# A recommendation tower on one core: which fields are fetched by product instead of by gather, and the order of the stages around them

### Which function is being tuned?

```python
e = jnp.stack([tbl_0[ids[:, 0]], ..., tbl_25[ids[:, 25]]], axis=1)      # 512 x 26 x 128
combined = jnp.concatenate([dense[:, None, :], e], axis=1)              # 27 vectors a sample
interactions = jnp.einsum('bfd,bgd->bfg', combined, combined)
iu, ju = jnp.triu_indices(27, k=1)                                      # 351 pairs a sample
z = jnp.concatenate([dense, interactions[:, iu, ju], dense], axis=1)    # 607 wide
h = jnp.maximum(z @ W_top1 + b_top1, 0.0)                               # 607 x 512
h = jnp.maximum(h @ W_top2 + b_top2, 0.0)                               # 512 x 256
y = h @ W_top3                                                          # 256 x 1
```

### Which lines change?

Fields 6, 2, 3 and 7 join the picked ones, the last three with tables of 1,250 rows (10 matmuls instead of 8 for each part), so 12 fields are picked and 14 gathered; gathers fall from 75 to 63 (tile 0 keeps 21, tiles 1 to 3 have 14 each instead of 18). The late fields are 0, 1, 4 and 5. The ids for picking are 16-bit and carry only the picked fields. Still six fields are picked before tile 0's products; the six others come after them, with tile 1's turns and tile 0's layers put between them, and `vecT` of tile 1 receives the picked fields in two portions (`SPREADS`). The moves of `z` into `packed` are issued from the queues of SyncE and ScalarE in every tile, where only the last tile did so. In tiles 2 and 3 the fill is 20 and 16 transposes for a tile instead of 20, 24 and 24; layer 1 and layer 2 of the tile before come earlier, layer 2 ahead of the last tile's products. In the last tile the dense part of layer 1 comes before the late products, and those have 16 columns a side instead of 4.

```diff
 SHARE = 125
 RING = 28
 WARM_UP = 45
-FILL = [20, 24, 24]
+FILL = [20, 16]
 BEFORE = 6
-PICKED_FIRST, PICKED_LATER = [8, 17, 18, 20, 25], [11, 13, 14]
+PICKED_FIRST, PICKED_LATER = [8, 17, 18, 20, 25], [6, 11, 13, 14, 2, 3, 7]
 PICKED = PICKED_FIRST + PICKED_LATER
 NP, NF = len(PICKED), len(PICKED_FIRST)
-ACT_LOTS = [0, 2, 2, 2, 1, 1, 1, 2]
-LATE = [0, 1, 2, 3]
+ACT_LOTS = [0, 2, 2, 2, 2, 2, 2, 2, 2, 2, 2, 2]
+SPREADS = [(0, 1 + NF), (0, 9), (9, 1 + NP)]
+LATE = [0, 1, 4, 5]
 REST = [f for f in range(FIELDS) if f not in PICKED + LATE]
 NL = len(LATE)
+LATE_COLS = 16
 ORDER = [f + 1 for f in LATE] + [0] + [f + 1 for f in PICKED + REST]
@@ -52,9 +55,10 @@
 REST_GROUPS = cut(NL + 1 + NP, NV)
 LATE_GROUP = range(0, NL)
-GROUPS = ([(0, g) for g in REST_GROUPS + cut(NL + 1 + NF, NL + 1 + NP) + [LATE_GROUP]]
+FIRST_GROUPS = REST_GROUPS + cut(NL + 1 + NF, NL + 1 + NP) + [LATE_GROUP]
+GROUPS = ([(0, g) for g in FIRST_GROUPS]
           + [(t, g) for t in range(1, TILES) for g in REST_GROUPS + [LATE_GROUP]])
-NG0, NG = len(REST_GROUPS) + 2, len(REST_GROUPS) + 1
+NG0, NG = len(FIRST_GROUPS), len(REST_GROUPS) + 1
 SEQUENCE = [(n, t, v) for n, (t, group) in enumerate(GROUPS) for v in group]
 GATHER_OF = {(t, v): k for k, (n, t, v) in enumerate(SEQUENCE)}
 FIRST_TURNS = [[], [0], [1], [2, 3], [4], []]
...
         idx = sb("idx", [TB, TILES, FIELDS], i32)
-        idb = sb("idb", [128, 2, BATCH], i32)
...
         last_h1p = [h1p[:, 0:HALF], bank(0, 0)[:, 0:HALF]]
         last_h1Tp = [h1Tp[:, 0:C1 // 2, :], bank(1, 0)[:, 0:HALF].rearrange("p (a b) -> p a b", b=TB)]
         last_h2p = turned[0][:, 0:N2 // TB, :].rearrange("p a b -> p (a b)")
-        late_gram = bank(1, 1)[:, 0:Q * SIDE * NL].rearrange("p (k c) -> p k c", c=SIDE * NL)
+        late_gram = gram[1][:, :, :].rearrange("p a (b c) -> p (a b) c", c=SIDE * LATE_COLS)
         ids_in = sem("ids_in")
         idb_in = [sem(f"idb_in{k}") for k in range(2)]
...
@@ -239,12 +249,21 @@
         def parts(c):
             return slice(c[0], c[-1] + 1)
-        def move_block(queue, t, n):
-
-            c, r, j0, j1 = BLOCKS[n]
+        def move_blocks(queue, t, blocks):
+
+            queue.wait_ge(z_dve, GRAMS * (t + 1))
+            queue.wait_ge(z_act, GRAMS * (t + 1))
+            if t == 0:
+                queue.wait_ge(pads_zero, 2)
+            else:
+
+                queue.wait_ge(phi_ready, t)
+                queue.wait_ge(plo_ready, t)
             skip = NL if t == LAST else 0
-            queue.dma_start(packed[r:r + block_rows(j0, j1), c, :],
-                            z[j0 + 1 - skip:NV - skip, j0 - skip:j1 - skip, :]).then_inc(packed_in, 16)
+            for n in blocks:
+                c, r, j0, j1 = BLOCKS[n]
+                queue.dma_start(packed[r:r + block_rows(j0, j1), c, :],
+                                z[j0 + 1 - skip:NV - skip, j0 - skip:j1 - skip, :]).then_inc(packed_in, 16)
         @block.sync
         def _(sp):
...
@@ -283,37 +301,34 @@
             load_ids(3)
             load_table(3)
             sp.dma_start(w1d[:, :, :], w1_dense.rearrange("(c p) n -> p c n", p=D)).then_inc(w1d_in, 16)
-            load_ids(4)
-            load_table(4)
-            load_w1p(0)
-            load_ids(5)
-            load_table(5)
-            load_w1p(1)
-            for m in range(6, NP):
+            for m in (4, 5, 6):
                 load_ids(m)
                 load_table(m)
+            load_w1p(0)
+            load_ids(7)
+            load_table(7)
+            load_w1p(1)
+            move_blocks(sp, 0, SP_BLOCKS)
+            load_ids(8)
+            load_table(8)
             sp.dma_start(w2s[:, :, :], w2.rearrange("(c p) n -> p c n", p=128)).then_inc(small_in, 16)
+            for m in range(9, NP):
+                load_ids(m)
+                load_table(m)
             sp.dma_start(b2s[:, :], b2.to_broadcast([128, N2])).then_inc(small_in, 16)
             sp.dma_start(w3s[:, :], w3.to_broadcast([128, N2])).then_inc(small_in, 16)
-            for t in range(TILES):
-                sp.wait_ge(z_dve, GRAMS * (t + 1))
-                sp.wait_ge(z_act, GRAMS * (t + 1))
-                if t == 0:
-                    sp.wait_ge(pads_zero, 2)
-                else:
-
-                    sp.wait_ge(phi_ready, t)
-                    sp.wait_ge(plo_ready, t)
-                for n in SP_LAST if t == LAST else range(len(BLOCKS)):
-                    move_block(sp, t, n)
+            for t in range(1, TILES):
+                move_blocks(sp, t, SP_BLOCKS)
             sp.wait_ge(y_ready, TILES)
             sp.dma_start(out, y[:, :]).then_inc(stored, 16)
             sp.wait_ge(stored, 16)
...
@@ -409,7 +424,7 @@
                         few = quad(k)[:, s:s + SIDE, :]
                         last = nc.tensor.matmul(late_gram[s * Q:s * Q + ROWS, k, :],
                                                 few.rearrange("p s v -> p (s v)")[:, 0:ROWS],
-                                                few[:, :, 0:NL], start=True, stop=True)
+                                                few[:, :, 0:LATE_COLS], start=True, stop=True)
                 last.then_inc(gram_done, 1)
             def dense_part(acc, cols):
...
                     dense_part(last_h1p[half], cols[half])
+
+            def last_layers():
+
+                early, late = range(1, CHUNKS), range(0, 1)
                 pe.wait_ge(phi_ready, TILES)
                 for half in range(2):
                     upper_part(last_h1p[half], cols[half], early)
@@ -514,35 +533,46 @@
             pe.wait_ge(spread, 1)
             products(0)
             for m in range(BEFORE, NP):
-
-                pe.wait_ge(z_dve, m - BEFORE + 1)
-                pe.wait_ge(z_act, m - BEFORE + 1)
+                if m - BEFORE < GRAMS:
+
+                    pe.wait_ge(z_dve, m - BEFORE + 1)
+                    pe.wait_ge(z_act, m - BEFORE + 1)
                 pick(m)
-                turn(1, m - BEFORE)
+                if m == 6:
+                    turn(1, 0)
+                if m == 7:
+                    turn(1, 1)
+                if m == 8:
+                    layer1(0)
+                if m == 9:
+                    turn(1, 2)
+                    turn_hidden(0)
+                if m == 10:
+                    turn(1, 3)
+            layer2(0)
             for t in range(TILES - 1):
                 if t > 0:
                     stay_warm(FILL[0])
                     turn(t + 1, 0)
                     stay_warm(FILL[1])
+                    layer1(t)
                     turn(t + 1, 1)
-                    stay_warm(FILL[2])
-                turn(t + 1, 2)
-                layer1(t)
-                turn(t + 1, 3)
-                turn_hidden(t)
+                    turn_hidden(t)
+                    turn(t + 1, 2)
+                    layer2(t)
                 if t + 1 == LAST:
                     copied(group_no(LAST, NG - 1))
-                    pe.wait_ge(spread, TILES)
+                    pe.wait_ge(spread, len(SPREADS) + LAST - 1)
                     products(LAST, first=NL)
-                    layer2(t)
                     turn(LAST, NG - 1)
+                    last_dense()
                     copied(len(GROUPS))
                     late_products()
                 else:
-                    layer2(t)
-                    turn(t + 1, 4)
+                    if t > 0:
+                        turn(t + 1, NG - 1)
                     copied(group_no(t + 1, NG))
-                    pe.wait_ge(spread, t + 2)
+                    pe.wait_ge(spread, len(SPREADS) + t)
                     products(t + 1)
             last_layers()
...
@@ -670,30 +700,42 @@
             table_rest(6)
             mark(7)
             table_rest(7)
-            for t in range(TILES - 1):
+            group_copy(1, 0)
+            mark(8)
+            table_rest(8)
+            group_copy(1, 1)
+            w1_rest(0)
+            w1_rest(1)
+            packed_rest(1)
+            mark(9)
+            table_rest(9)
+            mark(10)
+            table_rest(10)
+            dense_rest(1)
+            group_copy(1, 2)
+            mark(11)
+            table_rest(11)
+            group_copy(1, 3)
+            output(0)
+            gram_copy(1)
+            for t in range(1, TILES - 1):
                 group_copy(t + 1, 0)
-                if t == 0:
-                    w1_rest(0)
+                packed_rest(t + 1)
                 group_copy(t + 1, 1)
-                if t == 0:
-                    w1_rest(1)
-                packed_rest(t + 1)
+                dense_rest(t + 1)
                 group_copy(t + 1, 2)
-                dense_rest(t + 1)
-                group_copy(t + 1, 3)
+                output(t)
                 if t + 1 == LAST:
                     gram_copy(LAST)
-                    output(t)
                     group_copy(LAST, NG - 1)
                 else:
-                    output(t)
                     group_copy(t + 1, NG - 1)
```

(135 more changed lines are left out.)

### Where does the old version spend its time?

How to read it: one execution, slowest core, us unless ns; L and a number is a source line. 1 busy time by engine, 2 the same in 40 slices (tenths; PEclk the granted TensorE clock), 3 DMA queues, 4 the chain that set the end, 5 groups by cost and what they waited for, 6 DMA issues and landing times.

```text
span 179.2 us, 2800 instructions
## 1 busy us (share of the span) xinstructions
PE 120.9 (67%) x1149; PEld 103.1 (58%) x1149; DVE 57.7 (32%) x121; ACT 59.6 (33%) x117; POOL 78.2 (44%) x82
## 2 busy tenths in 40 slices
PE   6879966974000013689677217999388999979884
PEld 6866735753000012579456116998267997869863
DVE  0498667660800000079513002211013411250400
ACT  4058673653000010499530002531213720510420
POOL 4787777777777746003777760067200000000000
PEclk9999999699655555599999755799969999996579
DMA  4996799999912212001121220022100000010000
GB/s 55 250 258 166 209 288 269 264 224 206 268 49 54 59 29 59 4 2 35 48 59 46 57 58 5 4 60 61 30 0 0 18 21 0 4 32 10 0 0 0
DMA packets 8240, 14.58 MB, mean 81 GB/s; under 512 B 2384, under 2 KB 4364, under 8 KB 8228
## 3 DMA queue, kind: packets, MB, share of 16 engines
q1 hardware_dynamic: 5695, 9.43, 21.6%
q0 software_dynamic: 2400, 4.92, 10.3%
q10 hardware_dynamic: 133, 0.07, 0.1%
HBM read 13.78 MB, written 0.00 MB: 77 GB/s over the span
## 4 chain that ended last, share of the span: by engine, by line
PE 40%; issue 30%; POOL 9%; DMA 7%; ACT 4%; another core or an unknown queue 4%; DVE 4%; SPq 1%; DVEq 0%
PE gram L398 13%; POOL rows L329 9%; DMA rows<-in_tbl,idx 4%; PE h1p L371 4%; PE gram L352 4%; PE gram L347 3%; PE h1Tp L460 3%; PE gram L410 3%; PE turned L365 2%; DMA packed<-z 2%; SPq L246 1%; PE h1p L423 1%; DMA idx<-in_ids 1%; PE h1p L429 1%
## 5 line engine op out<-in xcount | busy, mean ns | idle before, releaser
L329 POOL DMA_INDIRECT rows<-in_tbl,idx x75 | 77.4, 1032 | 47.9 <-PE turned L365 23.6
L398 PE MATMUL gram<-vecT 128*59 128x52 f32 (+1 forms) x512 | 22.6, 249 | 39.0 <-issue 37.8
L398 PEld LDWEIGHTS gram<-vecT 128*59 128x59 f32 (+1 forms) x512 | 20.4, 161 | 41.9 <-issue 40.5
L559 DVE COPY z<-gram 27x416 f32<-27x416 f32 (+1 forms) x16 | 9.0, 564 | 49.4 <-PE gram L398 49.2
L590 DVE TENSOR_SCALAR onehot<-idb,rowid 125x512 fp32r<-125x512 int32 (+1 forms) x53 | 20.5, 456 | 9.9 <-DMA idb<-in_ids_by_field 8.2
L347 PE MATMUL gram<-onehot,hi 125*128 125x512 f32 (+1 forms) x64 | 17.8, 410 | 4.6 <-issue 4.5
L552 ACT COPY vecT<-turned 128x512 f32<-128x512 f32 (+1 forms) x10 | 5.4, 542 | 36.8 <-issue 22.3
L347 PEld LDWEIGHTS gram<-onehot,hi 125*128 125x128 f32 x64 | 11.8, 197 | 8.9 <-issue 5.4
L371 PE MATMUL h1p<-ident 128*128 128x128 f32 x136 | 16.4, 277 | 0.0
L559 ACT COPY z<-gram 27x416 f32<-27x416 f32 (+1 forms) x16 | 7.8, 486 | 24.2 <-PE gram L398 24.1
L352 PE MATMUL gram<-onehot,lo 125*128 125x512 f32 (+1 forms) x64 | 15.5, 385 | 0.4 <-DVE lo L580 0.4
(11 more groups left out here) (75 smaller groups left out, 120.9 us busy)
## 6 DMA issues: line engine op xcount, KB each, us to landing
raw<-in_tbl SPq DMA_DIRECT2D x8, 480.0 KB
idb<-in_ids_by_field SPq DMA_DIRECT2D x8, 256.0 KB
rows<-in_tbl,idx POOLq DMA_INDIRECT x75
w1p<-in_w_packed SPq DMA_DIRECT2D x2, 512.0 KB
w1d<-in_w_dense SPq DMA_DIRECT2D x1, 512.0 KB
w2s<-in_W_top SPq DMA_DIRECT2D x1, 512.0 KB
whole<-in_dense_t SPq DMA_DIRECT2D x1, 256.0 KB
packed<-z SPq DMA_DIRECT2D x4, 55.0 KB
```

The source lines that it names most:

```text
L329: pool.indirect_dma_start(rows[:, place(t, v), :], None, tables[f][:, :], bass.IndirectOffsetOnAxis(ap=idx[:, t, f:f + 1], axis=0)).then_i ...
L398: last = nc.tensor.matmul(gram[n][s * Q:s * Q + rows_of, k, 0:SIDE * (COLS - first)], few.rearrange("p s v -> p (s v)")[:, first:ROWS], fe ...
L559: return copy(z[0:NV - skip, 0:cols, a:a + BATCH_K], gram[n][s * Q:s * Q + NV - skip, :, s % SIDE * cols:(s % SIDE + 1) * cols] .rearrange ...
```

### How fast was the old version?

| | |
|---|---|
| time, median of 3 runs | 182.18 us (182.04 to 184.5) |
| time of the profiled execution | 180.95 us |
| its span | 179.2 us |
| TensorE busy | 120.9 us (67%) |
| VectorE, ScalarE, GpSimd busy | 57.7, 59.6, 78.2 us |
| mean granted clock of TensorE | 0.829 of full |
| fill transposes (L371) | 136, 277 ns each |
| indirect gathers (L329) | 75, 1,032 ns each |

### What happened to the run time?

New time over old: 0.983, so faster.

| | before | after |
|---|---|---|
| median, 10 runs each | 182.31 us (179.69 to 186.01) | 181.06 us (177.65 to 184.51) |
| ratio, with its 95% interval | | 0.983 (0.976 to 0.991) |
| time of the profiled execution | 180.95 us | 177.13 us |
| its span | 179.2 us | 174.9 us |
| mean granted clock of TensorE | 0.829 | 0.883 |

The change makes the kernel 1.7% faster, about 3 us, where 17 us were forecast; the interval leaves open whether it is more or less than 2%. The ratio is taken over the executions within 1.5% of each kernel's fastest, so it isn't the quotient of the medians.

A forecast was written before the change was run, and what follows sets the result against it. Bounds: table transfers to about 42 us, then instructions late beside gathers until 74 us. Products end at 78.5, 110 and 143 us for tiles 0, 1 and 3; a 19 us tail gives span 162, time 165 us (156 to 177, 8 in 10).

The forecast's parts named there:

- the 14 us that were forecast ahead of the tail: Start to the end of tile 3's products: they were to end at 143 us instead of 156.8.
- the stage of six picks: Between tile 0's and tile 1's products: some 22 us on TensorE, 28 us allowed with two table buffers; products end at 110.
- Tile 0's products end where they did: First stage: the first 49 gathers and six picks stay ahead of the products, which end at 78.5 us as before.
- the stall for instructions that arrive late beside gathers: Tile 0: TensorE nearly idle from about 42 to 74 us, read as instructions arriving late while gathers run.
- That the products of tile 1 would then run without gaps: Tile 1: products take 4 us, as the gaps of before lie in a time of gathers now over.
- Steps of tiles 2 and 3: Product stages of tiles 2 and 3: from 25.9 and 17.3 us to about 17 and 16, ending at 143 us.
- The 7 us in which ScalarE waited beside gathers: Step of tile 2: 6.99 us of ScalarE's late copy goes, as all gathers should be over by then.
- moves from two queues and fewer fill transposes: Steps of tiles 2 and 3: these and one group less to turn take perhaps 1.3 us more from each.
- The tail: 19 us instead of 22.4: After the last products: layer 2, 1.94 us, and the output behind it leave the tail, for 19 us or so.
- The sum: Whole kernel: products end at 143 us, the tail takes 19 or so; span 162 us, time about 165 us.
- The strongest way to the slow side: Six picks: the 24 us instruction stall returns as table loads fill queues from 80 to 105 us; about 190 us; slower 0.07.

### Why was the prediction wrong?

The main cause of the measured outcome: the 14 us that were forecast ahead of the tail (tile 3's products done at 143 us instead of 156.8) didn't come, they were done at 157.4 us; and what was gained is what the width of the late products gives by itself. The step that failed most is the stage of six picks, 28 us allowed and 35.0 measured.

The late products are the 128 small matmuls by which the last tile's four late fields enter. With 16 columns a side instead of 4, put alone into the kernel before, the ratio is 0.984 (0.975 to 0.994), against 0.983 (0.976 to 0.991) for the whole change. TensorE's granted clock over the last tile's layer 1 goes from 0.53 to 1.00, from near half of 2.4 GHz to all of it, and the tail (from the end of the last tile's products to the end) from 22.4 to 18.9 us.

One measurement doesn't fit: 4 columns in the changed kernel still gave 0.980 (0.969 to 0.991), though its profile shows half clock and a tail of 23.9 us. That profile is of an execution of 185.04 us at mean clock 0.817, and the ratio goes by three of 178.14 to 179.68 us at 0.864 to 0.875, of which no trace exists. So the width is shown to bring the gain by itself; that the changed kernel needs it for its gain is not shown.

The clock in this case: before the change TensorE ran 128 late matmuls of 8 columns (4 columns a side, two sides), and the clock fell while they ran. After it 32 columns took no longer (3.75 us for 128, 29 ns each) and the clock held. The Trainium skill, "TensorE: Matmul & The Clock Gate", section "What's actually happening", says that the gate goes by how busy the array has been recently; that the clock over the next stage was 0.53 behind the narrow matmuls and 1.00 behind the wide ones agrees, though the profile calls TensorE busy through both. The same page, section "Wait — 56ns, not 53.3ns?", says that start-to-start never drops below about 25 ns however small N is; the 30 ns at 8 columns (3.80 us for 128 at full clock, in the changed kernel with its tail put back) and the 29 ns at 32 agree. The width isn't all that decides: in two of six profiles with 32 columns the clock fell within 1.5 us of their start, which made them 5.3 us long, but it was back before layer 1.

Point by point:

- **Tile 0's products end where they did** (78.5 us forecast, 79.4 measured): right. I took the stall for instructions that arrive late beside gathers. What was shown is that it goes with the gathers: when they were held back, the 128 products took 4.54 us and ended at 47.8 us. It was not shown what is late. The kernel as a whole went only to 177.92 us against 182.99, as a stall of 13 us came back at 88 us beside the same gathers.
- **Tile 1: "I allow 28 us" for six picks, products end at 110 us**: this is the term that failed most. From the end of tile 0's products to the start of tile 1's it took 35.0 us, and they ended at 118.2. I priced the picks by TensorE (22 us) and put 6 us on top for the two table buffers. TensorE alone was busy for 30.0 of the 35.4 us from 79 to 114.4 us, as tile 0's layers and tile 1's turns (transposes of gathered rows) stand in that stretch too, and no term held them. And the loads were slow: the tables of 1,250 rows were on the way 6 to 8 us each (one issued at 92.75 us was cast to its upper part at 100.75; the next was issued at 100.97 only, when the rest before it was made, and cast at 107.28). Leaving some 7 us of matmuls out of this stage brought tile 1's products only 1.8 us forward (at a clock of 0.85 against 0.94). That the products of tile 1 would then run without gaps was right: 3.8 us instead of 16.2.
- **Steps of tiles 2 and 3: 17 and 16 us**: 20.4 and 18.9 us. The 7 us in which ScalarE waited beside gathers are gone, as forecast. But "moves from two queues and fewer fill transposes take perhaps 1.3 us more from each" has no ground. The second queue brings the rows 0.3 us sooner: from the first issue to the copy 5.84 us before (140.78 to 146.62) and 5.57 after (139.79 to 145.36). The fill (transposes of the identity) ran while TensorE would have waited for those rows: after the change it still waits 2.3 us for them. The terms themselves gave 17.6 us for the first step (25.9 - 7.0 - 1.3), which was rounded down to 17. And in tile 3's step I took layer 2 out of the tail and put it nowhere: it now stands in this step, 2 us and a wait for its input.
- **The tail: 19 us instead of 22.4**: measured 17.5, so the size was nearly right, by luck, for the wrong reason. I credited the order, layer 2 and the output behind it. From the end of tile 2's products to the end the kernel took 39.6 us before, 36.3 with the whole tail changed and 36.2 with the width alone: what the order takes from the tail it adds to the stage ahead. The clock, which decided it, was in the profile of before (slices at 0.6, 0.5 and 0.7 of full from 161 to 175 us), and the forecast doesn't mention it.
- **The sum**: 162 us of span forecast, 174.9 measured. Of the 12.9 us, 8.2 lie ahead of the end of tile 1's products, 3.4 and 2.9 in the two steps, and the tail gives 1.5 back.
- **The strongest way to the slow side**, a stall among the six picks, didn't come: they were slow, but by their loads.

So the exchange of four gathered fields for picked ones is about even. In the profiles it removed 12.4 us of gaps and 5.5 us of the next step, 17.9 together, and added 15.9 and 1.1 us. With the tail put back the changed kernel took 183.07 us (four runs, 178.07 to 184.59), against 181.01 for the kernel before measured beside it, too few runs to tell a per cent.

### What carries over to other kernels?

Where a burst of tiny matmuls stands ahead of a dense stage, look at the granted clock of that stage: more columns may cost nothing in the burst and give the stage its clock (here 3.75 us for 32 columns, 3.80 for 8). A stage moved off the tail is only a gain if the stage that takes it had room; add it there in the sum. Work that replaces gathers must be priced by its own loads and buffers, not by the engine that is busiest with it.

### What did the runs show of the hardware?

Beside a long run of indirect gathers at one in 1.25 us, TensorE got its small matmuls in steps of 0.70 us or a multiple, from 42 to 75.7 us, with nothing in the profile to wait for; ScalarE had waits of 7 to 22 us for work that was done. Each time it ended some 2 to 5 us after the last gather of the run (gathers end at 70.9 us, free run from 75.69; 98.8 and 101.37 with the gathers held back). In other stretches with gathers at the same pace, as from 86 to 95 us in the changed kernel, TensorE's waits all have a cause in the profile. What lies beneath wasn't tried.

The move of 303 rows of 512 B took 5.8 to 6.1 us from issue to use on one queue and 5.6 on two. With its largest part split in two (16 rows of `z` and one) it took 3.6 us in the last tile; where ScalarE had other work before the copy that uses the rows, only 0.5 us of these 2.0 could be seen.
